# Second attention: the weighing's operands as f32 in one product a head, in place of bf16 halves in four

## The edit

In the second attention `ph` and `pl` go, and with them the copies and subtractions that made them. `pT` gets a second pair of buffers, by the batch's parity, so the exponential of batch b waits for the weighing of batch b - 2. The values are kept as one f32 tile per parity (`va1`), and the subtraction for their low half goes. `weigh` makes one f32 product a head. Spilled values go to DRAM as f32 in one transfer. The counts of the semaphores follow.

```diff
-        va1 = [[sb(f"va1{p}{n}", [P, NH, D1 + 1], BF16) for n in "hl"] for p in range(2)]
+        va1 = [sb(f"va1{p}", [P, NH, D1 + 1]) for p in range(2)]
...
-        pT = [sb(f"pT{h}", [P, 2, QH, P]) for h in range(2)]
-        ph = [sb(f"ph{h}", [P, 2, QH, P], BF16) for h in range(2)]
-        pl = [sb(f"pl{h}", [P, 2, QH, P], BF16) for h in range(2)]
+        pT = [[sb(f"pT{p}{h}", [P, 2, QH, P]) for h in range(2)] for p in range(2)]
...
-                    for part in range(2):
-                        sp.dma_start(keptv[i, part], va1[p][part][:, :, :].rearrange(flat)).then_inc(L1.v_io[p], 16)
+                    sp.dma_start(keptv[i], va1[p][:, :, :].rearrange(flat)).then_inc(L1.v_io[p], 16)
...
-                def low_halves(b, h):
-
-                    for n in range(2):
-                        c = slice(2 * n, 2 * n + 2)
-                        pool.wait_ge(L1.ph_done[h], b + 1)
-                        if b >= 1:
-                            pool.wait_ge(L1.pv_full, 4 * (b - 1) + 2 * h + n + 1)
-                        nc.gpsimd.tensor_tensor(pl[h][:, :, c, :], pT[h][:, :, c, :], ph[h][:, :, c, :], ALU.subtract)\
-                            .then_inc(L1.pl_done, 1)
...
                 def weigh(b, g):
 
                     p, h = b % 2, g // 2
-                    pe.wait_ge(L1.pl_done, 4 * b + g + 1)
+                    pe.wait_ge(L1.exp_done, 2 * b + h + 1)
...
                     for j in range(QH):
                         n, r = 2 * (g % 2) + j // 2, j % 2
-                        for m, (pp, part) in enumerate(((ph, 0), (ph, 1), (pl, 0), (pl, 1))):
-                            last = nc.tensor.matmul(ps[:, j * (D1 + 1):(j + 1) * (D1 + 1)], pp[h][:, r, n, :],
-                                                    va1[p][part][:, QH * g + j, :], start=(m == 0), stop=(m == 3))
+                        last = nc.tensor.matmul(ps[:, j * (D1 + 1):(j + 1) * (D1 + 1)], pT[p][h][:, r, n, :],
+                                                va1[p][:, QH * g + j, :], start=True, stop=True)
                     last.then_inc(L1.pv_full, 1)
...
                 def exponential(b, h):
 
                     act.wait_ge(L1.s_full, 4 * b + 2 * h + 2)
-                    if b >= 1:
-                        act.wait_ge(L1.pl_done, 4 * (b - 1) + 2 * h + 2)
-                    nc.scalar.activation(pT[h][:, :, :, :].rearrange("p r c n -> p r (c n)"), S1, ACT.Exp, scale=D1 ** -0.5)\
+                    if b >= 2:
+                        act.wait_ge(L1.pv_full, 4 * (b - 2) + 2 * h + 2)
+                    nc.scalar.activation(pT[b % 2][h][:, :, :, :].rearrange("p r c n -> p r (c n)"), S1, ACT.Exp, scale=D1 ** -0.5)\
                         .then_inc(L1.exp_done, 1)
...
-                def high_half(b, h):
-
-                    dve.wait_ge(L1.exp_done, 2 * b + h + 1)
-                    if b >= 1:
-                        dve.wait_ge(L1.pv_full, 4 * (b - 1) + 2 * h + 2)
-                    nc.vector.tensor_copy(ph[h][:, :, :, :], pT[h][:, :, :, :]).then_inc(L1.ph_done[h], 1)
...
-                def low_values(n):
-
-                    for k, u in enumerate((2, 0)):
-                        hi, lo = [va1[n % 2][part][:, 4 * u:4 * u + 8, 0:D1].rearrange("p (b h) d -> p b h d", b=2)
-                                  for part in range(2)]
-                        dve.wait_ge(L1.vh_done, 2 * n + k + 1)
-                        nc.vector.tensor_tensor(lo, sf[:, u:u + 2, 0:UC].rearrange("p b (h d) -> p b h d", d=D1), hi,
-                                                ALU.subtract).then_inc(L1.v_free, 1)
```

More of the change, by code:

```diff
@@ L396, in build @@
         base1, end1 = upto1[:, 0:E1], upto1[:, 1:E1 + 1]
-        tile_past = pT[0][0:1, :, :, :].rearrange("p r c n -> p (r c n)")[:, 0:NT1 * E1]\
+        tile_past = pT[0][0][0:1, :, :, :].rearrange("p r c n -> p (r c n)")[:, 0:NT1 * E1]\
             .rearrange("p (t e) -> p t e", e=E1)
@@ L435, in build @@
         keptb = nc.dram_tensor("keptb", (NSPILL, P, NCH * P), BF16, kind="Internal").ap()
-        keptv = nc.dram_tensor("keptv", (NSPILL, 2, P, NH * (D1 + 1)), BF16, kind="Internal").ap()
+        keptv = nc.dram_tensor("keptv", (NSPILL, P, NH * (D1 + 1)), F32, kind="Internal").ap()
         out_rows = out.rearrange("p b d -> (p b) d")
@@ L514, in __init__ @@
                 (self.s_full, self.exp_done, self.m_full, self.max_done, self.c_full, self.c_done, self.moved_full,
-                 self.moved_done, self.lg_done, self.pl_done, self.vh_done, self.pv_full,
+                 self.moved_done, self.lg_done, self.pv_full,
                  self.pv_free, self.biased) = [sem(n) for n in (
                      "s_full", "exp_done", "m_full", "max_done", "c_full", "c_done", "moved_full", "moved_done",
-                     "lg_done", "pl_done", "vh_done", "pv_full", "pv_free", "biased")]
-                self.ph_done = [sem(f"ph_done{h}") for h in range(2)]
+                     "lg_done", "pv_full", "pv_free", "biased")]
                 self.veA_done, self.rsA_done, self.xn_ready = [sem(n) for n in ("veA_done", "rsA_done", "xn_ready")]
@@ L625, in reload_values @@
                     sp.wait_ge(L1.pv_full, 4 * (n - 2) + 4)
-                    for part in range(2):
-                        sp.dma_start(va1[n % 2][part][:, :, :].rearrange("p c n -> p (c n)"), keptv[n - 2, part])\
-                            .then_inc(L1.v_io[n % 2], 16)
+                    sp.dma_start(va1[n % 2][:, :, :].rearrange("p c n -> p (c n)"), keptv[n - 2]).then_inc(L1.v_io[n % 2], 16)
                 load(((zero, "zero"),), zero_loaded)
@@ L762, in _ @@
                 for p in range(2):
-                    for part in range(2):
-                        nc.gpsimd.memset(va1[p][part][:, :, D1:D1 + 1], 1.0 - part).then_inc(const_done, 1)
+                    nc.gpsimd.memset(va1[p][:, :, D1:D1 + 1], 1.0).then_inc(const_done, 1)
                 def rstd_first(n):
@@ L936, in attention @@
                     fetch(5)
-                    low_halves(0, 0)
                     fetch(6)
                     bias(2)
-                    low_halves(0, 1)
                     bias(3)
@@ L948, in attention @@
                             score(b // QH - 2)
-                        if inside(b):
-                            low_halves(b, 0)
                         if inside(b + 3):
@@ L954, in attention @@
                             fetch(b + 6)
-                        if inside(b):
-                            low_halves(b, 1)
                     score(NQD - 2)
@@ L1184, in front @@
                             fill_front(*due["fill"])
-                            pe.wait_ge(const_done, 14)
+                            pe.wait_ge(const_done, 12)
                             coarse_across(0)
@@ L1221, in front @@
                             if r == 0:
-                                pe.wait_ge(const_done, 16)
+                                pe.wait_ge(const_done, 14)
                             rank_front(r)
@@ L1346, in weigh @@
                     elif b < NKV:
-                        pe.wait_ge(L1.v_io[p], 32 * reloaded(b))
+                        pe.wait_ge(L1.v_io[p], 16 * reloaded(b))
                     else:
@@ L1674, in fill_front @@
                             act.wait_ge(o_full, O_USE["pv", QH * (n - 1) - 1] + 1)
-                        act.wait_ge(const_done, 14 if n == 0 else 15)
+                        act.wait_ge(const_done, 12 if n == 0 else 13)
                         last = nc.scalar.copy(vq[p][:, :, :, 0:D0].rearrange("p u h d -> p (u h) d"),
@@ L1772, in values_ahead @@
                     act.wait_ge(L1.v_full, i + 1)
-                    need(act, L1.v_io[i % 2], 32 * (i // 2))
+                    need(act, L1.v_io[i % 2], 16 * (i // 2))
                     for u in range(2):
-                        nc.scalar.copy(va1[i % 2][0][:, 8 * u:8 * u + 8, 0:D1],
-                                       sf[:, 2 * (i % 2) + u, :].rearrange("p (h d) -> p h d", d=D1)).then_inc(L1.vh_done, 1)
+                        nc.scalar.copy(va1[i % 2][:, 8 * u:8 * u + 8, 0:D1],
+                                       sf[:, 2 * (i % 2) + u, :].rearrange("p (h d) -> p h d", d=D1)).then_inc(L1.v_free, 1)
                 def take_values(n):
@@ L1781, in take_values @@
                     for u in (2, 0):
-                        nc.scalar.copy(va1[n % 2][0][:, 4 * u:4 * u + 8, 0:D1].rearrange("p (b h) d -> p b h d", b=2),
-                                       sf[:, u:u + 2, 0:UC].rearrange("p b (h d) -> p b h d", d=D1)).then_inc(L1.vh_done, 1)
+                        nc.scalar.copy(va1[n % 2][:, 4 * u:4 * u + 8, 0:D1].rearrange("p (b h) d -> p b h d", b=2),
+                                       sf[:, u:u + 2, 0:UC].rearrange("p b (h d) -> p b h d", d=D1)).then_inc(L1.v_free, 1)
                 def exponential(b, h):
                     act.wait_ge(L1.s_full, 4 * b + 2 * h + 2)
-                    if b >= 1:
-                        act.wait_ge(L1.pl_done, 4 * (b - 1) + 2 * h + 2)
```

(26 more changed lines are left out.)

## The program it belongs to

```python
def _L1_xattn_ref(x, cond, w_q, w_k, w_v, w_out, b_out):
    scale = D_HEAD ** (-0.5)
    q = (x @ w_q).reshape(B, SQ, N_HEADS, D_HEAD)
    k = (cond @ w_k).reshape(B, SKV, N_HEADS, D_HEAD)
    v = (cond @ w_v).reshape(B, SKV, N_HEADS, D_HEAD)
    attn = jnp.einsum('bqhd,bkhd->bhqk', q, k) * scale
    attn = jax.nn.softmax(attn, axis=-1)
    out = jnp.einsum('bhqk,bkhd->bqhd', attn, v).reshape(B, SQ, N_HEADS * D_HEAD)
    return out @ w_out + b_out
...
x = x + _L0_xattn_ref(_layernorm(x, axis=-1), ctx_768, mask_BxS_bk0, L0_xattn_Wq, L0_xattn_Wkv)
x = x + _L0_ffn_ref(_layernorm(x, axis=-1), ...)
x = x + _L1_xattn_ref(_layernorm(x, axis=-1), ctx_768, L1_xattn_w_q, ..., L1_xattn_b_out)
x = x + _L1_ffn_ref(_layernorm(x, axis=-1), L1_ffn_w_router, ...)
```

## The kernel as it stood

| | before |
|---|---|
| median of 3 runs | 851.4 us (849.93 to 851.87) |
| profiled execution | 855.06 us, span 853.4 us |
| TensorE busy | 819.6 us (96%) |
| TensorE weight loads busy | 705.5 us (83%) |
| VectorE busy | 612.3 us (72%) |
| ScalarE busy | 548.9 us (64%) |
| GpSimd busy | 476.1 us (56%) |
| mean granted TensorE clock | 0.979 |

### One profiled run, no edit

The page is one execution under the profiler, slowest core; times in us unless marked ns, Lnnn a source line. Parts: engine busy times, 40 slices in busy tenths (PEclk is TensorE's granted clock), DMA queues, the critical chain, the costliest instruction groups (busy, mean ns, idle before and its releaser), DMA issues.

```text
span 853.4 us, 31448 instructions
## 1 busy us (share of the span) xinstructions
PE 819.6 (96%) x11902; PEld 705.5 (83%) x11902; DVE 612.3 (72%) x1735; ACT 548.9 (64%) x1209; POOL 476.1 (56%) x575
## 2 busy tenths in 40 slices
PE   7999999899899989999999999999999999899997
PEld 3666666566699978998999999999999999897997
DVE  7888888756566658997777777777777767654664
ACT  4888887554578766666575666657566664225774
POOL 6223444366425457885656556575664534663666
PEclk9999999896999999999999999999999999999999
DMA  6444665625645433433554011010100000245441
GB/s 164 129 123 129 208 197 171 162 78 211 208 118 144 139 119 117 152 102 116 157 191 152 21 30 32 20 33 18 33 21 25 20 4 2 95 148 160 129 129 36
DMA packets 85877, 90.51 MB, mean 106 GB/s; under 512 B 15250, under 2 KB 70745, under 8 KB 84963
## 3 DMA queue, kind: packets, MB, share of 16 engines
q1 hardware_dynamic: 76674, 71.26, 27.8%
q0 software_dynamic: 8256, 17.01, 6.3%
q10 hardware_dynamic: 800, 0.24, 0.1%
HBM read 44.70 MB, written 42.01 MB: 102 GB/s over the span
## 4 chain that ended last, share of the span: by engine, by line
PE 81%; DVE 8%; issue 5%; ACT 2%; POOL 2%; DMA 2%; SPq 0%; DVEq 0%; POOLq 0%; ACTq 0%
PE of L1355 8%; PE sf L1309 8%; PE jf L1239 7%; PE sf L1280 4%; PE sf L1535 4%; PE mf L1266 4%; PE sf L1544 4%; PE jf L1248 4%; PE sf L1613 3%; PE sf L1248 3%; PE sf L1446 3%; PE sf L1037 3%; PE of L1084 2%; PE mf L1336 2%; DVE cmx L1971 2%
## 5 line engine op out<-in xcount | busy, mean ns | idle before, releaser
L886 POOL TENSOR_TENSOR pl<-pT,ph 128x512 bf16<-128x512 f32 x128 | 146.3, 1167 | 105.3 <-DVE ph L2237 99.4
L2243 DVE TENSOR_REDUCE cmxb<-mf 128x8 bf16<-128x1024 f32 x64 | 78.2, 1222 | 44.0 <-PE mf L1336 44.0
L810 POOL DMA_INDIRECT buf<-gu,slots x64 | 64.4, 1007 | 68.1 <-issue 24.1
L1971 DVE TENSOR_REDUCE cmx<-mf 128x8 bf16<-128x1024 f32 x64 | 78.2, 1222 | 22.1 <-PE mf L1065 21.6
L1790 ACT ACTIVATE pT<-sf 128x1024 f32<-128x1024 f32 x64 | 66.6, 1041 | 28.7 <-PE sf L1319 28.7
L875 POOL DMA_INDIRECT gb<-eo,slots x64 | 66.0, 1031 | 19.0 <-issue 17.6
L1309 PE MATMUL sf<-qTs,kTs 64*128 64x128 f32 x1024 | 74.4, 285 | 1.0 <-ACT pT L1790 1.0
L1683 ACT ACTIVATE pTf<-sf 128x1024 f32<-128x1024 f32 x64 | 62.6, 1020 | 12.1 <-PE sf L1044 11.8
L1309 PEld LDWEIGHTS sf<-qTs,kTs 64*128 64x128 f32 x1024 | 62.1, 187 | 6.4 <-issue 1.5
L975 POOL DMA_INDIRECT out<-rows x47 | 46.2, 983 | 31.6 <-issue 18.6
L1239 PE MATMUL jf<-wo,oT 128*128 128x128 f32 x496 | 62.9, 280 | 0.0
(11 more groups left out here) (346 smaller groups left out, 2694.3 us busy)
## 6 DMA issues: line engine op xcount, KB each, us to landing
buf<-zero SPq DMA_DIRECT2D x12, 516.0 KB, 7.5
rows<-buf SPq DMA_DIRECT2D x47, 129.0 KB, 2.1
buf<-zero SPq DMA_DIRECT2D x22, 256.0 KB, 3.7
eo<-zero SPq DMA_DIRECT2D x22, 256.0 KB
ctxT<-in_ctxP SPq DMA_DIRECT2D x24, 192.0 KB, 3.0
rows<-buf SPq DMA_DIRECT2D x71, 64.0 KB, 2.0
gu<-in_gu SPq DMA_DIRECT2D x4, 1024.0 KB, 7.0
kept<-kTs SPq DMA_DIRECT2D x6, 512.0 KB, 4.6
```

Source lines behind the costliest of these rows:

```text
L810: nc.gpsimd.indirect_dma_start(out=buf0[:, :], out_offset=bass.IndirectOffsetOnAxis(ap=slots0[:, k, b:b + 1], axis=0), in_=xna0[:, b, :], ...
L886: nc.gpsimd.tensor_tensor(pl[h][:, :, c, :], pT[h][:, :, c, :], ph[h][:, :, c, :], ALU.subtract)\
L1971: nc.vector.reduce_max(to, mf[:, :, :].rearrange("p c (j k) -> p c j k", j=QH), AX.X)\
L2243: nc.vector.reduce_max(cmx1[b % 2][:, :].rearrange("p (r k) -> p r k", r=2)[:, :, 4 * h:4 * h + 4], M1p[:, :, :].rearrange("p r (c k) -> p ...
```

## Timing with the edit

New time over old: 1.053, so slower.

The changed kernel takes 897.63 us (median of 10 runs, 894.08 to 900.83) against 851.88 us (10 runs, 848.92 to 855.12): ratio 1.053, 95% interval 1.0504 to 1.0557. Its profiled execution took 898.43 us, span 896.7 us.

A forecast was written before the change was run, and what follows sets the result against it. The prediction took TensorE to bound the kernel in the middle of the second attention. It summed 851.4 + 51 (f32 products) - 3 (idle time given back) = 899 us, between 886 and 909.

The forecast's parts named there:

- That TensorE bounds the stretch: Middle of the second attention, 550 to 600 us: TensorE busy 50.00 of 50 us, so only its own work counts.
- That an f32 product costs two records 111 ns apart, whatever its columns: Weighing: 128x128 f32 weights set the pace, two loads 111 ns apart, 0.22 us a head; narrow columns don't help.
- That four bf16 products are cheaper: Weighing before the change: bf16 products start 30 to 31 ns apart, 0.12 us a head, 0.49 us for four heads.
- The size, plus 51 us for 128 weighings at 0.40 us more: Second attention: a weighing goes from 0.49 to 0.89 us, 128 times, plus 51 us, nearly all on the path.
- The 3 us given back from TensorE's idle time: TensorE idle 6.5 us from 290 to 450 and 2.5 us from 700 to 740, partly on removed halves; 3 us counted.
- The sum, plus 48 us: Whole kernel: 851.4 us plus 51 us for the products minus 3 us of idle time gives 899 us.
- The other side, 846 us if the pace followed the 65 columns: Weighing: a record's pace follows 65 columns, 0.11 us a head, kernel near 846 us; chance of faster 0.04.

## Looking back

### Why the prediction was right

The main cause of the 46 us (897.63 for 851.88) is TensorE's own work in the weighing of the second attention. One f32 product with a 128x128 weight tile costs about 0.22 us a head, where four bf16 products cost 0.12 us, and TensorE was already fully busy there. With four bf16 products a head put back in the changed kernel, all its buffers and waits kept and the low halves left out, the time was 848.35 us, beside 850.31 us for the kernel before, and the 128 weighings and what lies between them took 50.6 us less than in the changed kernel.

- **That TensorE bounds the stretch**: right. It was busy for 50.00 of 50 us in the middle of the second attention before and after, at a granted clock of 1.00. VectorE's work in that stretch fell from 37.25 to 24.52 us and GpSimd's from 30.68 to 11.62, and no time came of it.
- **That an f32 product costs two records 111 ns apart, whatever its columns**: right, and this was the step that decided the sign. It was read from four routing products of the kernel before, with 8 moving columns. After the change eight loads took 0.97 us, 111 ns apart, with 65 columns. With 130 moving columns in three of four products they took 0.97 us again and the kernel 898.42 us. With weights of 64 columns in place of 128 they were 57 ns apart and the kernel took 866.6 us. So the width of the f32 weights sets the pace, and not the moving columns or a fixed cost of a record. That it is their load, and not something else that grows with this width, is the nearest reading and was not separated. "TensorE: Matmul & The Clock Gate" of the Trainium skill, under "LDWEIGHTS (loading the stationary operand)", has a load take its columns divided by 1.2, in ns, which gives an estimate of 107 ns for 128 columns and 53 for 64. The traces agree within 4 ns, with 111 and 57.
- **That four bf16 products are cheaper**: right. They start 31 ns apart with a load each, a quarter of the f32 record's 111 ns. "TensorE: Matmul & The Clock Gate" of the Trainium skill, under "Weight-path perf modes — Fast Weight Load (FWL) and DoubleRow", says that Fast Weight Load is on when the number of weights is 128 and their type is not FP32. The two spacings fit that; no run here switches it by itself.
- **The size, plus 51 us for 128 weighings at 0.40 us more**: right as a whole, 50.6 us and 0.395 us. The parts fitted less well, so that it came this close is in part luck: a weighing with f32 products took 0.94 us and not 0.89 up to the next product's start, and one with bf16 products took 0.49 us in three cases of four but 0.58 us in the fourth. That is 0.43 us more on average, and part of what separates it from 0.395 us lies in the products beside the weighings, which got a little shorter (the transposes behind one of them went from 0.56 to 0.54 us).
- **The 3 us given back from TensorE's idle time**: right in size, and read from the wrong wait. The idle time had been read as 6.5 us from 290 to 450 us and 2.5 us from 700 to 740. Only 3.6 us of it lay between the first and the last weighing; the other 5.4 us lay ahead of them and behind them and stayed (5.6 us after, in stretches of the same length). The 3.6 us fell to 0.9, and to 1.1 with four bf16 products put back. By the profile 2.6 us of them had been two waits near the start for VectorE's divide, which frees an output bank, and not for the halves themselves. In the time it could be seen only in the stretch from the first to the last weighing, 402.0 us before and 399.6 us with the copies and waits gone and the same number of bf16 products, so 2.4 us. In whole times the two differ by 2 us, a ratio of 0.998 with an interval from 0.9947 to 1.0014, which does not tell it from nothing.
- **The sum, plus 48 us**: the medians have 45.75 us and the stretch of the weighings 48.2 us. What lies outside that stretch was not in the sum. The two spans, 43.3 us apart, would have given another size still: the changed run had a lead of 5.1 us ahead of the weighings. It stood already at the start of the first feed-forward, before which ten microseconds ran at a clock of 0.53 in one run and 0.87 in the other, and where TensorE waited 2.75 us for a copy of keys in the kernel before and 0.67 us in the changed one.
- **The other side, 846 us if the pace followed the 65 columns**: fell, by the run with 130 columns. (With 5 us off for the products and 3 us for the waits its own terms give 843 us.)

### What to carry to other kernels

In this kernel an f32 product with 8, 65 or 130 moving columns was paid by the width of its weights: two records of 111 ns each for 128x128. Four bf16 products of halves with 65 columns were cheaper (0.12 us for 0.22), though they are four times as many. Before merging products, find in the trace one of the new type with fewer columns than yours; if its spacing is the same as that of a wide one, the columns are not the price. Work taken off engines that run beside a full TensorE gives nearly nothing: with four bf16 products kept, some 230 us less busy time (VectorE 612.3 to 528.4 us, GpSimd 476.1 to 330.1) bought 2.4 us in the stretch of the weighings, and in the whole time nothing that stands clear of the noise. What it can buy is TensorE's idle time there, so read that between the first and the last of the products that change and not over a rounder stretch.

### What the runs showed of the hardware that was not expected

- An f32 record of 130 moving columns costs no more than one of 65: eight loads in 0.97 us with either. Twice the columns are free there.
- Narrow weights between wide ones do not give their full gain: with 64 of 128 columns the loads came 57 ns apart, but a weighing of eight records took 0.61 us and not 0.46 us, as the next group's first load began 0.21 us after the last narrow load and no longer ahead of its own product. It was 0.61 to 0.62 us for each of the 71 such weighings read between 450 and 700 us, whatever followed, and the products beside them lost some 0.2 us a batch more. Whether the change of width does that was not tested.
- Ahead of the second attention TensorE ran at a mean granted clock of 0.53, 0.87, 0.87, 0.58 and 0.78 from 200 to 210 us in the five traces (the kernel before, the changed one, with 130 columns, with half the weights, with four bf16 products), and the first weighing began between 311.7 and 317.5 us. In the three of them that have the same program in that stretch (the changed kernel, with 130 columns, with half the weights) the clock was 0.87, 0.87 and 0.58, and the first weighing began at 312.4, 311.7 and 313.9 us. So part of such a difference belongs to the run and not to the change. Not all of it need be: at 0.53, near that 0.58, the kernel before began its first weighing at 317.5 us, 3.6 us later.
